# A graph attention kernel: the step loops of all engines written out as straight programs

## The chip, the cores and the metric

The kernel runs on one core of one Trainium2 chip. The metric is the time of the whole kernel on the device, in microseconds; before the change it is the median of three runs.

## The reference, cut to what matters

One graph attention layer over 8 graphs of 2048 nodes with 256 features, a residual and a layer norm:

```python
# x: (8, 2048, 256) f32, adj: (8, 2048, 2048) int32, W: (256, 256), a: (512, 1)
Wh = einsum('bnd,od->bno', x, W)
s1, s2 = Wh @ a[:256, 0], Wh @ a[256:, 0]
e = leaky_relu(s1[:, :, None] + s2[:, None, :], 0.2)
e = where(adj > 0, e, -9e15)
y = x + einsum('bij,bjd->bid', softmax(e, axis=-1), Wh)
out = (y - mean(y)) / sqrt(var(y) + 1e-5)      # over the 256 features
```

## The kernel before, in words

The work is a chain of 128 steps: 8 batches (graphs) of 4 groups of 4 steps. A group is 512 query rows, a step 128 of them. All engines go through the same steps, each with a program of its own, and they meet at semaphores alone. In step `s` (group `G`, column `c` of it):

- TensorE (PE) makes the attention output of 128 rows: 16 key tiles with three matmuls each (L506, L508, L510: the products of the fp16 halves of the weights `w` and the values `v`), 48 matmuls of 257 columns into `acc`. Ahead of them, in the same step, it does a share of the next batch's projection: the transposes of an x tile (L447, `x_tile`), and six matmuls of L487 into `ps_w` for the tile of 16 steps later. In every other step it transposes packed adjacency words (L455, `code_pair`).
- VectorE (DVE) folds and packs the adjacency bits, unpacks them after the transpose (L762, L765), makes the attention weights of the next group (L780, four a step), the low halves of the projection (L676, L829), and, for the rows that PE finished, the division, the residual (L708) and the moments (L714, L720).
- ScalarE (ACT) turns the adjacency words into bytes (L624), copies and scales the projection (L593, L610 to L616), normalises finished rows (L577) and stores them.
- GpSimd (POOL) makes the inverse standard deviation (L415 to L422) and packs words for the weights.
- SyncE (SP) issues the loads: adjacency quarters of 1 MB (L299), x for the projection (L328), x for the residual (L341), and rows of s1 (L321). Each waits for the buffer that it writes to be free.

At the end DVE checks whether all intermediate values lay in the range for which this scheme holds (the verdict, L852 to L864). Every engine reads the verdict and, where it is bad, runs `general()`, a slow general path with loops of its own; with these inputs it is jumped over.

Each engine's program has a function `group(b, gp, gpar, par)` that emits four steps, and `run` (L264) emits all groups. For PE, DVE, ACT and POOL `run` writes out batches -1 (the projection of batch 0 alone) and 0; batches 1 to 6 are a loop, and batch 7 is written out again. The outer loop has three rounds of two batches, `par` telling which of two `v` buffers is read. For each `par` an inner loop has two rounds, whose body is two groups (eight steps). So a batch is written once in the code as eight steps, which run twice. SP has a loop of the same form over batches 0 to 5 (L346 to L350). In the loops the wait values and addresses are made from the loop's registers (`wait` at L260; `known` for SP, L284). In the looped groups the class `At` (L235) can't know at build time which step it is in, so every condition such as `self.xpose = not last or self.s + 17 < STEPS` is taken as true there. On DVE, `chain` counts the links of `dve_chain`; `chain.round` sets its base from the loop's registers, with 12 links a group.

Of the kernel before, what the change touches and what calls it, by code (L numbers as in the profile page):

```python
# [67 lines left out]
def gat_kernel(nc, x, adj, W, a, out):  # L68
    B, N, D = x.shape
# [4 lines left out]
    GN = N // GR  # L74
# [6 lines left out]
    GROUPS = B * GN  # L81
# [7 lines left out]
    with ExitStack() as ctx:  # L89
# [170 lines left out]
        def wait(eng, s, value):  # L260
            if not isinstance(value, int) or value > 0:
                eng.wait_ge(s, value)

        def run(eng, group):  # L264

            for g in range(2 * GN):
                group(g // GN - 1, g % GN // 2, g % 2, 1 - g // GN)
            with eng.Fori(0, (B - 2) // 2) as pair:  # L270
                for par in (1, 0):
                    with eng.Fori(0, 2) as gp:
                        for gpar in range(2):
                            group(pair * 2 + (2 - par), gp, gpar, par)
            for g in range(GN):
                group(B - 1, g // 2, g % 2, 1)

        @block.sync
        def _(sp):
# [4 lines left out]
            def known(*values):  # L284


                for value in values:
                    if not isinstance(value, int):
                        sp.compute_val(value)

            def x_rows(X):
                return xf[bass.ds(X * GR, GR), :].rearrange("(c p) d -> p c d", p=P)

            def load_quad(X, c, masks):

                src = adjf[bass.ds(X * GR, GR), c * QC:(c + 1) * QC].rearrange("(p r) j -> p r j", r=R)
                known(src.offset * 4, masks)
                wait(sp, mask_ok, masks)
                sp.dma_start(adj_q[:, c], src).then_inc(adj_in[c], 16)  # L299
# [12 lines left out]
            def group(b, gp, gpar, par):  # L312
                G = b * GN + gp * 2 + gpar
                static = isinstance(G, int)
                if not static or -1 <= G < GROUPS - 2:

                    src = s1_dram[bass.ds(G + 2, 1), :].broadcast_to([P, GR])
                    known(src.offset * 4, 32 * b + 16 * gp + 32, G * 4 + 4)
                    wait(sp, s1_out[gpar], 32 * b + 16 * gp + 32)
                    wait(sp, w_ok, G * 4 + 4)  # L320
                    sp.dma_start(s1r[:, gpar], src).then_inc(s1_in[gpar], 16)  # L321

                if not static or 0 <= G <= GROUPS - 5:

                    src = x_rows(min(G + 5, GROUPS - 1) if static else G + 5)
                    known(G * 4 + 16, src.offset * 4)
                    wait(sp, xT_ps, G * 4 + 16)
                    sp.dma_start(xg[:, (gpar + 1) % 2], src).then_inc(x_in[(gpar + 1) % 2], 16)  # L328
                for c in range(4):
                    X, slot = (G + 2, 3) if c == 0 else (G + 3, c - 1)  # L330
                    if not static or G >= -1 and X < GROUPS:

                        load_quad(X, slot, G * 4 + c + 8)
                    if c == 1 and (not static or -1 <= G < GROUPS - 1):

                        src = x_rows(G + 1)
                        known(src.offset * 4, G * 4 + B0)
                        wait(sp, bn_ok, G * 4 + B0)
                        if static and G < 1:
                            sp.wait_ge(xT_ps, G * 4 + 16)  # L340
                        sp.dma_start(xr[:, (gpar + 1) % 2], src).then_inc(xr_in[(gpar + 1) % 2], 16)  # L341


            for g in range(GN):
                group(-1, g // 2, g % 2, 1)
            with sp.Fori(0, (B - 2) // 2) as pair:  # L346
                for par in range(2):
                    with sp.Fori(0, 2) as gp:
                        for gpar in range(2):
                            group(pair * 2 + par, gp, gpar, par)  # L350
            for g in range(2 * GN):
                group(B - 2 + g // GN, g % GN // 2, g % 2, g // GN)

            def general():

# [292 lines left out]
        def _(dve):  # L648
# [17 lines left out]
            chain = Count()  # L666
# [66 lines left out]
            def first_mask(slot):  # L733

                dve.wait_ge(adj_in[slot], 16)
                nc.vector.tensor_scalar(
                    bytes_of[:, slot * QC * R:(slot + 1) * QC * R].rearrange("p (j r) -> p r j", r=R),
                    adj_q[:, slot], 0, 1.0, ALU.is_gt, ALU.mult).then_inc(mask_ok, 1)

            def fold(pair, half):  # L740

                wait(dve, mask_ok, pair * 2 + 2)
                nc.vector.scalar_tensor_tensor(out=quarters[:, half, 0::2], in0=quarters[:, half, 1::2],
                                               scalar=bits[:, 1:2], in1=quarters[:, half, 0::2],
                                               op0=ALU.logical_shift_left, op1=ALU.bitwise_or).then_inc(folded, 1)
# [23 lines left out]
            def neighbours(c, first):  # L769

                wait(dve, words_ok, first + c + 1)
                return link(nc.vector.tensor_scalar(cq[:, c % 2], words[:, bass.ds((first + c) * TQ, TQ), 1],
                                                    1.0, None, ALU.mult))
# [9 lines left out]
                                                          op0=ALU.max, op1=ALU.mult)  # L783
                last.then_inc(w_ok, 1)

            per_group = 4 * 3
            seen = {}

            def group(b, gp, gpar, par):
                static = isinstance(b, int) and isinstance(gp, int)  # L790
                G = b * GN + gp * 2 + gpar
                if not static or G == GROUPS - GN:
                    chain.round(seen["start"] + (G - GN) * per_group)
                for c in range(4):
                    at = At(b, gp, gpar, c, par)
                    s, n, m, i = at.s, at.s + 16, at.s + 4, c % 2
                    t = at.gp * 8 + gpar * 4 + c
                    rows = Finish(at)
                    if at.first_masks:
                        first_mask(at.first_masks - 1)  # L800
                    if rows.on:
                        rows.divisor()
                    if at.fold:
                        fold(at.G * 2 + (c + 5) // 2, (c + 5) // 2 % 2)
                    if at.xpose:
                        x_low(1 - i, n + 1)
                    if at.fold:
                        pack(at.G * 2 + (c + 5) // 2, (c + 5) // 2 % 2)
                    if rows.on:
                        rows.residual()  # L810
                    if at.split:

                        first = (at.b + (at.gp if gpar else 0)) * GN if not static else (at.G + 1) // GN * GN
                        quad = neighbours(c, first)
                        unpack(c, at.G * 2 + 2 + c // 2, m)
                    if rows.on:
                        rows.moments()
                        rows.variance()
                        rows.check()
                    if at.split:  # L820
                        if c == 0:

                            wait(dve, s1_in[1 - gpar], 32 * at.b + 16 * at.gp + 16 * ((gpar + 1) // 2) + 16)
                        weights(c, m, 1 - gpar, quad)
                    if at.proj:

                        vt = v[:, 1 - par, bass.ds(t, 1), :, :].rearrange("p o k d -> p (o k) d")
                        wait(dve, hi_ok, n + 1)
                        nc.vector.scalar_tensor_tensor(out=vt[:, LO, 0:DV], in0=ps_w[i][:, NX:NX + DV],  # L829
                                                       scalar=dj[:, i:i + 1], in1=vt[:, HI, 0:DV],  # L830
                                                       op0=ALU.mult, op1=ALU.subtract).then_inc(lo_ok, 1)
                    if at.first_fold is not None:
                        fold(at.first_fold, at.first_fold)
                        pack(at.first_fold, at.first_fold)
                    if at.first_quad is not None:
                        quad = neighbours(at.first_quad, 0)
                        unpack(at.first_quad, at.first_quad // 2, at.first_quad)
                        wait(dve, s1_in[0], 16)
                        weights(at.first_quad, at.first_quad, 0, quad)
                if static and G == GN - 1:  # L840
                    seen["start"] = chain.base + chain.n

            run(dve, group)
            rows = Finish(At(B - 1, 1, 1, 3, 1), back=0)
# [112 lines left out]
```

## Time and profile before

| | us |
|---|---|
| median of 3 runs | 872.05 (871.82 to 872.81) |
| the profiled execution, its own time | 874.03 |
| the profiled execution, its span from first to last instruction | 872.1 |

| engine | busy, share of the span | instructions |
|---|---|---|
| PE, matmuls | 828.1 us, 95% | 7316 |
| PE, weight loads | 724.4 us, 83% | 7316 |
| DVE | 782.2 us, 90% | 2014 |
| ACT | 546.1 us, 63% | 775 |
| POOL | 157.3 us, 18% | 582 |

The times of rows are microseconds from the start of the span. Register, branch, semaphore and DMA-issuing instructions don't count as busy. The chain of work that ended last is followed back from the last instruction, at each piece to what released it; "issue" in it is time in which an engine waited for nothing that the profile shows. The queues q1 and q10 carry the kernel's own transfers, the queues q8 and q14 instructions.

### The profile page before, as it was taken

The numbers are of one execution on the slowest core, as the hardware profiler recorded it, in microseconds if no ns is written. First come the engines' busy times: TensorE is split into PE (matmuls) and PEld (weight loads), VectorE is DVE, ScalarE is ACT, GpSimd is POOL, SyncE is SP. The second block draws the span as 40 slices with busy tenths as digits, with TensorE's granted clock in tenths as the row PEclk, the third lists the DMA queues.
The fourth block names the chain that finished last, engine by engine and source line by source line (L and its number), as shares of the span: only waits on it lengthen the run. The fifth ranks groups of instructions, "written<-read, shape, count | busy, mean of one in ns | idle before, by whom it ended". The sixth has DMA issues, their size and how long they took to land.

```text
span 872.1 us, 22454 instructions
## 1 busy us (share of the span) xinstructions
PE 828.1 (95%) x7316; PEld 724.4 (83%) x7316; DVE 782.2 (90%) x2014; ACT 546.1 (63%) x775; POOL 157.3 (18%) x582
## 2 busy tenths in 40 slices
PE   5579999999999999799999999979999999999996
PEld 4368888888888888588888888868888888888885
DVE  4888999999999999689999989979999999999972
ACT  4476666767676676466767666757666676766411
POOL 0001121211212121111211212111212121122221
PEclk9769999999999999899999999999999999999999
DMA  9999999999999999879999999978999999999300
GB/s 319 148 241 269 216 227 232 267 263 230 242 220 230 239 258 254 195 163 225 268 255 233 247 194 249 224 240 227 218 257 206 255 244 261 242 235 244 133 26 25
DMA packets 141032, 194.48 MB, mean 223 GB/s; under 512 B 21536, under 2 KB 71456, under 8 KB 140960
## 3 DMA queue, kind: packets, MB, share of 16 engines
q1 hardware_dynamic: 107168, 176.70, 80.7%
q10 hardware_dynamic: 33792, 16.85, 7.3%
q8 instruction: 42, 0.69, 0.4%
q14 instruction: 30, 0.25, 0.1%
HBM read 176.69 MB, written 16.84 MB: 222 GB/s over the span
## 4 chain that ended last, share of the span: by engine, by line
PE 89%; DMA 2%; issue 1%; DVE 1%; SPq 0%; ACT 0%
PE acc L508 26%; PE acc L510 25%; PE acc L506 25%; PE ps_w L487 9%; PE ps_x L447 3%; DMA xg<-in_x 2%; PE ps_c L455 2%; DVE w L780 0%; SPq L299 0%; ACT mask L624 0%; SPq L321 0%; DVE yb L708 0%; DVE in_range L855 0%; DVE st L714 0%; DVE all_ok L858 0%
## 5 line engine op out<-in xcount | busy, mean ns | idle before, releaser
L508 PE MATMUL acc<-v,w 128*128 128x257 f16 x2048 | 563.8, 275 | 0.0
L506 PE MATMUL acc<-v,w 128*128 128x257 f16 x2048 | 559.4, 273 | 0.0
L510 PE MATMUL acc<-v,w 128*128 128x257 f16 x2048 | 557.1, 272 | 1.3 <-issue 1.3
L780 DVE SCALAR_TENSOR_TENSOR w<-s1r,cq,ps_e 128x512 f32<-128x512 f32 x512 | 348.0, 742 | 2.7
L624 ACT ACTIVATE mask<-adj_q,consts 128x2048 uint8<-128x2048 int32 x124 | 321.2, 2590 | 3.1 <-DMA adj_q<-in_adj 1.4
L506 PEld LDWEIGHTS acc<-v,w 128*128 128x128 f16 x2048 | 198.7, 97 | 32.4 <-issue 1.6
L510 PEld LDWEIGHTS acc<-v,w 128*128 128x128 f16 x2048 | 202.3, 99 | 26.7
L508 PEld LDWEIGHTS acc<-v,w 128*128 128x128 f16 x2048 | 199.5, 97 | 26.1
L577 ACT ACTIVATE yb<-yb,nb,rs 128x256 f32<-128x256 f32 x128 | 76.9, 601 | 113.0 <-POOL nb L422 108.4
L593 ACT ACTIVATE xT<-ps_x 128x256 f16<-128x256 f32 x128 | 49.1, 384 | 155.9 <-PE ps_x L447 150.6
L415 POOL TENSOR_TENSOR ve<-mv,consts 128x1 f32<-128x1 f32 x128 | 24.3, 190 | 526.7 <-DVE mv L720 522.3
L487 PE MATMUL ps_w<-wt_hl,xT 128*128 128x259 f16 x768 | 112.8, 285 | 0.0
L765 DVE TENSOR_SCALAR ps_e<-ps_c,bits 128x256 int32<-128x256 int32 x192 | 98.8, 545 | 0.0
L487 PEld LDWEIGHTS ps_w<-wt_hl,xT 128*128 128x128 f16 x768 | 77.8, 101 | 11.1
L676 DVE SCALAR_TENSOR_TENSOR xT<-ps_x,xT 128x256 f16<-128x256 f32 x129 | 54.1, 420 | 27.7 <-ACT xT L593 21.0
L418 POOL TENSOR_TENSOR rs<-ve,consts 128x1 f32<-128x1 f32 x128 | 70.3, 549 | 12.0
L829 DVE SCALAR_TENSOR_TENSOR v<-ps_w,dj,v 128x257 f32 (+1 forms) x128 | 61.7, 482 | 7.0 <-ACT v L616 7.0
L708 DVE SCALAR_TENSOR_TENSOR yb<-acc,rd,xr 128x256 f32<-128x256 f32 x128 | 61.1, 477 | 0.5
L616 ACT ACTIVATE v<-ps_w,dj 128x257 f32 (+1 forms) x128 | 61.3, 479 | 0.0
L610 ACT ACTIVATE dj<-ps_w,consts 128x1 f32<-128x1 f32 x128 | 33.5, 262 | 43.9 <-PE ps_w L487 42.6
L447 PE MATMUL ps_x<-ident,xg 128*128 128x128 f32 x242 | 48.1, 282 | 8.5 <-DVE xT L676 5.3
L700 DVE RECIPROCAL rd<-acc 128x1 f32<-128x1 f32 x128 | 20.7, 162 | 37.0 <-PE acc L510 26.5
(63 smaller groups left out, 417.9 us busy)
## 6 DMA issues: line engine op xcount, KB each, us to landing
adj_q<-in_adj SPq DMA_DIRECT2D x128, 1024.0 KB, 11.3
xr<-in_x SPq DMA_DIRECT2D x34, 512.0 KB, 13.6
out_y<-yb ACTq DMA_DIRECT2D x32, 512.0 KB
xg<-in_x SPq DMA_DIRECT2D x31, 512.0 KB, 7.8
s1r<-s_rows SPq DMA_DIRECT2D x31, 256.0 KB, 7.9
s_rows<-words ACTq DMA_DIRECT2D x32, 2.0 KB
w_sb<-in_L_gnn_W SPq DMA_DIRECT2D x1, 256.0 KB, 2.7
a_sb<-in_L_gnn_a SPq DMA_DIRECT2D x1, 2.0 KB, 2.5
```

Of the source, the lines that this page charges most:

```text
L418: nc.gpsimd.tensor_tensor(rs[:, i:i + 1], ve[:, i:i + 1], consts[:, 1:2], ALU.pow).then_inc(pool_chain, 1)
L447: mm = pe.transpose(ps_x[:, kb * P:(kb + 1) * P], rows[:, u // 4, u % 4, kb * P:(kb + 1) * P], ident[:])
L487: mm = pe.matmul(ps_w[c % 2][:, 0:NM], xT[:, c % 2, xp, kb, :], wt_hl[:, wp, kb, :], start=(kb == 0 and xp + wp == 0), stop=(kb == KB - 1 ...
L506: mm = pe.matmul(out, w_half[:, gpar, t, HIGH, c * P:(c + 1) * P], v[:, par, t, HI, 0:DV], start=(t == 0), stop=False)
L508: mm = pe.matmul(out, w_half[:, gpar, t, HIGH, c * P:(c + 1) * P], v[:, par, t, LO, 0:DV], start=False, stop=False)
L510: mm = pe.matmul(out, w_half[:, gpar, t, LOW, c * P:(c + 1) * P], v[:, par, t, HI, 0:DV], start=False, stop=(t == NT - 1))
L577: nc.scalar.activation(yb[:, slot, c], yb[:, slot, c], ACT.Identity, bias=nb[:, c % 2:c % 2 + 1], scale=rs[:, c % 2:c % 2 + 1]).then_inc(o ...
L616: nc.scalar.activation(vt[:, HI, 0:DV], bank[:, NX:NX + DV], ACT.Identity, scale=dj[:, i:i + 1]).then_inc(hi_ok, 1)
L624: nc.scalar.activation(bytes_of[:, slot * QC * R:(slot + 1) * QC * R].rearrange("p (j r) -> p r j", r=R), adj_q[:, slot], ACT.Sign, bias=c ...
L765: last = nc.vector.tensor_scalar(edge_words[:, i], codeT[:, c // 2], bits[:, k:k + 1], bits[:, 0:1], ALU.logical_shift_right, ALU.bitwise_and)
L780: last = nc.vector.scalar_tensor_tensor(out=w[:, slot, c * TQ + j], in0=s1r[:, slot], scalar=cq[:, c % 2, j:j + 1], in1=edge_bytes[:, j * ...
L829: nc.vector.scalar_tensor_tensor(out=vt[:, LO, 0:DV], in0=ps_w[i][:, NX:NX + DV], scalar=dj[:, i:i + 1], in1=vt[:, HI, 0:DV], op0=ALU.mult ...
```

## The change

All engines' step loops are removed: `run` and SP's program emit all groups of batches -1 to 7 one after the other with integers for `b`, `gp`, `gpar` and `par`. With integers, all wait values and addresses are constants, and the conditions of `At` are known for each step. DVE's `chain` counts on without a new base. The loops in `general()`, behind the verdict, stay.

```diff
@@ run, for PE, DVE, ACT and POOL
-            for g in range(2 * GN):
-                group(g // GN - 1, g % GN // 2, g % 2, 1 - g // GN)
-            with eng.Fori(0, (B - 2) // 2) as pair:
-                for par in (1, 0):
-                    with eng.Fori(0, 2) as gp:
-                        for gpar in range(2):
-                            group(pair * 2 + (2 - par), gp, gpar, par)
-            for g in range(GN):
-                group(B - 1, g // 2, g % 2, 1)
+            for g in range((B + 1) * GN):
+                group(g // GN - 1, g % GN // 2, g % 2, (g // GN + 1) % 2)
@@ SP
-            for g in range(GN):
-                group(-1, g // 2, g % 2, 1)
-            with sp.Fori(0, (B - 2) // 2) as pair:
-                for par in range(2):
-                    with sp.Fori(0, 2) as gp:
-                        for gpar in range(2):
-                            group(pair * 2 + par, gp, gpar, par)
-            for g in range(2 * GN):
-                group(B - 2 + g // GN, g % GN // 2, g % 2, g // GN)
+            for g in range((B + 1) * GN):
+                group(g // GN - 1, g % GN // 2, g % 2, (g // GN + 1) % 2)
@@ DVE
-            per_group = 4 * 3
-            seen = {}
-
             def group(b, gp, gpar, par):
                 static = isinstance(b, int) and isinstance(gp, int)
                 G = b * GN + gp * 2 + gpar
-                if not static or G == GROUPS - GN:
-                    chain.round(seen["start"] + (G - GN) * per_group)
...
-                if static and G == GN - 1:
-                    seen["start"] = chain.base + chain.n
```

## Rows read from the trace of the kernel before

**Rows 1.** The page: busy time, share of the span and instructions of each engine.

```profile
PE 828.1 (95%) x7316; PEld 724.4 (83%) x7316; DVE 782.2 (90%) x2014; ACT 546.1 (63%) x775; POOL 157.3 (18%) x582
```

**Rows 2.** The page: the chain that ended last, shares by engine.

```profile
PE 89%; DMA 2%; issue 1%; DVE 1%; SPq 0%; ACT 0%
```

**Rows 3.** The chain in order of time: start, duration, what; undisturbed steps.

```profile
107.12 0.67 PE ps_w L487 x6
...
119.76 0.67 PE ps_w L487 x6
...
157.66 0.67 PE ps_w L487 x6
...
208.16 0.67 PE ps_w L487 x6
...
258.67 0.67 PE ps_w L487 x6
```

**Rows 4.** The chain in order of time, around 359 us.

```profile
353.31 0.67 PE ps_w L487 x6
359.30 6.45 issue
...
366.86 1.30 PE ps_w L487 x6
...
375.11 0.67 PE ps_w L487 x6
```

**Rows 5.** The chain in order of time, around 570 us.

```profile
564.55 0.67 PE ps_w L487 x6
570.54 3.42 issue
...
577.83 1.28 issue
...
582.37 0.67 PE ps_w L487 x6
```

**Rows 6.** DMA queues from 57.2 to 157.6 us: packets, MB, share of 16 engines.

```profile
q8 instruction: 6, 0.10, 0.4%
```

**Rows 7.** DMA queues from 208.1 to 258.6 us, the whole list.

```profile
q1 hardware_dynamic: 6626, 11.04, 88.9%
q10 hardware_dynamic: 2112, 1.05, 9.0%
q14 instruction: 1, 0.01, 0.0%
```

**Rows 8.** DMA queues from 359.3 to 376 us.

```profile
q8 instruction: 3, 0.05, 1.3%
```

**Rows 9.** Who waited for whom, whole span: us in total, times, longest.

```profile
PE ps_c L455 <- issue: 9.9, 2, 6.4
...
PE ps_x L447 <- DMA xg<-in_x: 1.4, 2, 1.2
...
ACT mask L624 <- DMA adj_q<-in_adj: 1.4, 1, 1.4
...
PE acc L510 <- issue: 1.3, 1, 1.3
```

**Rows 10.** Busy by stretch: PE, PEld, DVE, ACT, POOL; granted clock, DMA share, GB/s.

```profile
157.66:208.16 50.50, 50.50 (x458) 44.74 (x457) 48.19 (x125) 34.70 (x48) 9.78 (x36) 1.00 0.94 240
...
353.31:375.11 21.80, 15.35 (x116) 12.56 (x115) 12.55 (x34) 8.48 (x12) 2.65 (x10) 0.84 0.71 197
564.55:582.37 17.82, 13.11 (x117) 11.06 (x115) 12.45 (x33) 8.68 (x12) 2.65 (x10) 1.00 0.83 242
```

**Rows 11.** The chain in order of time, x transposes of step 111.

```profile
771.60 0.22 PE ps_x L447 x2
```

**Rows 12.** The chain in order of time, the end.

```profile
864.24 0.18 DVE rd L700
...
867.83 0.16 DVE verdict L864
```

## The prediction

> **What bounds the kernel now.** I read the page first. TensorE (PE) shows matmuls for 95% of the span and VectorE (DVE) is busy for 90% [rows 1]; these shares alone don't say which of the two sets the pace. The chain of work that ended last does: 89% of it is PE, 2% DMA, and 1% is "issue", time in which an engine waited for nothing that the profile shows [rows 2]. So the kernel is bound by PE from step to step, and 1% of the span, some 9 us, stands there without a cause. The reader is to look for those 9 us.
>
> The chain in order of time gives the beat. The six projection matmuls of L487 run once a step, so the distance of two such entries is a step's length on PE. Undisturbed, two steps take 119.76 - 107.12 = 12.64 us, and eight steps take 50.54, 50.50 and 50.51 us in a row [rows 3]. I then went through the chain for entries that break this beat, and after the first 76 us there are two places. Around 359 us, two steps last 375.11 - 353.31 = 21.80 us instead of 12.63, with an "issue" of 6.45 us between [rows 4]. Around 570 us, two steps last 582.37 - 564.55 = 17.82 us, with "issue" of 3.42 and 1.28 us [rows 5]. Every other step of the 128 keeps the beat.
>
> Where are these places in the program? The looped part covers batches 1 to 6, that is steps 16 to 111, in three rounds of the outer loop of two batches (32 steps, 202 us) each. The looped part of the steps begins at about 157 us, so the second round begins at about 359 us and the third, 202 us and a first pause of 9 us later, at about 570 us. The pauses are the two back edges of the outer loop. The inner loop's back edges (208, 309, 420 us and so on) show no pause, nor does the entry at 157 us: 208.16 lies in the middle of eight-step distances of 50.50 and 50.51 us [rows 3].
>
> The list of DMA queues says why. q8 and q14 are the queues that carry instructions. In the stretch from 57 to 158 us, which is written out already, q8 moves 6 packets of 16 KB in 100 us [rows 6]. In the second pass of an inner loop, 208 to 259 us, q8 doesn't occur at all [rows 7], although PE ran 50 us of the same work: that code was at hand. In the 17 us behind the first outer back edge there are 3 packets at once [rows 8]. So the outer loop's jump goes back to code that is no longer at hand, and PE stands still until it has been fetched again. The waits of the span agree: PE's line L455, the first after the jump, waited 9.9 us in 2 times for "issue", and L510 once 1.3 us, in the middle of a run of matmuls that need no new data, where the block behind the first wasn't there yet [rows 9].
>
> The Trainium skill, "Runtime: NRT & Kernel Launch", section "Instruction fetch mechanics", states that prefetch is sequential and that a taken branch to a target outside the resident window must wait for a fetch; the trace agrees, with 6.45 and 3.42 us.
>
> **The change part by part.** *The outer loop goes, on all engines.* PE's two back edges are worth their whole excess over the beat, not the "issue" alone: 21.80 - 12.63 = 9.17 us at the first and 17.82 - 12.63 = 5.19 us at the second [rows 3 to 5]. At the first, 6.45 us are the standstill; the rest is that PE's clock had fallen by the time it ran again: the six matmuls of L487 take 1.30 us there where they take 0.67 elsewhere [rows 4], and the granted clock over these two steps is 0.84, from 1.00 before [rows 10]. Without the standstill there is no reason for the clock to fall, so I count this as gained too. Sum: **-14.36 us**. DVE, ScalarE (ACT) and GpSimd have pauses of their own at these points; they lie beside PE's and free nothing more.
>
> *What is late next in these places?* When PE's pause goes, DVE, ACT and the loads of adj must hold the beat through. Everywhere else they do: in the eight steps from 157.66 us DVE is busy for 48.19 of 50.50 us and DMA for 0.94 [rows 10], and PE doesn't wait. ScalarE waits for a load of adj 1.4 us in the whole span, once [rows 9]. So nothing is late next, and the cost of the cover is nil. It is thin, though: two to three us in 50 on DVE.
>
> *The inner loop goes.* Its back edges cost nothing that shows, and so their removal brings 0.
>
> *Waits for constants instead of registers, no register arithmetic.* The stretch from 107.12 to 157.66 us is written out in the kernel before and has constants; the next two eight-step stretches are looped and have registers. 50.54 against 50.50 and 50.51 us [rows 3]: on PE the registers cost nothing, since their arithmetic runs on the sequencer beside the matmuls. On the other engines it lies beside PE. I take 0; if anything the looped steps are 0.03 us quicker in eight, or 0.4 us in 96, and this is the upper bound of what straight fetching costs on the way.
>
> *Code is fetched throughout.* The second passes of the inner loops, 48 steps, now fetch too. By rows 6 that is 6 packets in 16 steps, about 18 more, each with 0.4% x 16 engines x 100.4 us / 6 = 1.07 us of one engine's time: 19 us of 16 x 870, nothing for the loads. For PE it matters only if a packet comes late; in the written-out stretch none did. I take 0, with 0.4 us (above) as the bound where all come in time; late packets are a rival below.
>
> *One step of projection for nothing.* At step 111 the loop also transposed an x tile of a batch that doesn't exist; with integers the condition is known, and its two transposes go: 0.22 us on PE [rows 11], where PE sets the beat. The ACT copy and the DVE subtraction behind them lie beside PE. **-0.22 us**.
>
> *SyncE (SP).* Its program loses the loop from batch 0 on, with the arithmetic for addresses ahead of each DMA. Its order stays, so each load has the same loads ahead of it. The one place where PE waits for a load after the start is an xg load behind adj, 1.4 us in 2 times in all [rows 9]. If SP issues it earlier, up to 1.4 us could go; but a transfer behind others in a full queue doesn't land earlier because it is queued earlier. I take 0 and keep -1.4 for the range.
>
> *The tail.* From the last matmuls to the end, 864.24 to 872.1, is DVE's last rows and the verdict [rows 12], and a jump over the general path in each engine. It stays; where the code's blocks end may shift the jump's fetch by about a us either way.
>
> **Sum.** 872.1 - 14.36 - 0.22 = 857.5 us of span. The profiled execution's own time, 874.03 us, is 1.93 above its span and 1.98 above the median of the runs, 872.05. I take the same difference off the median: 872.05 - 14.58 = **857.5 us**. With the bounds of the unknowns: -1.4 (SP) and -0.5 (tail) give 855.6, and +0.4, +1 for the tail and +0.8 for the spread of the runs give 859.7.
>
> **Rivals.** *A: one packet comes late somewhere in the straight program.* The pauses would not all go: one is traded for another of 3.4 to 5.2 us, 861 to 863 us. For it: q8 shares the 16 engines with loads that keep them 94 to 98% busy [rows 7, 10]. Against it: the written-out stretches, 57 to 158 and 778 to 864 us, have none.
>
> *B: every fetch shows a little.* If each of the some 13 to 18 additional packets stopped PE for its 1.07 us, 14 to 19 us would come back, and the time would be about 872, unchanged. The same section of the Trainium skill says that crossing a 16 KiB boundary is "mostly hidden", and "mostly" would allow for this. Against it: the eight steps before 157.66 have three to four fetches and are 0.04 us longer than the looped ones.
>
> *C, on the other side: fetching becomes the bound.* The place is the 48 steps that ran from code at hand; the mechanism is that PE empties its code faster than packets come through the full queues. The price of one late packet is that of a back edge, 5.19 us without the fall of the clock and 9.17 with it. From three late packets on (15.6 against 14.6 us) the kernel is slower; four of the smaller kind give 872.05 - 14.6 + 20.8 = 878 us. For it: the late second packet at 577.83 us [rows 5]. Against it: that one followed a jump, when nothing had been read ahead; six in a row beside the same loads came in time [rows 6].
>
> *D: DVE or the loads can't hold the beat without the two breaks* in which they catch up. After the pauses DMA is at 0.71 and 0.83 [rows 10]: it did catch up. Price: some us, 859 to 862. Against it: 283 us, from 76 to 359, without a break and without drift.
>
> **How the numbers follow.** The forecast, 855.6 to 859.7, gets 0.84; A 0.05, D 0.04, B 0.03 and C 0.04. The range is that of the forecast with the lower part of A and D: 855.6 to 860.8. A measurement here can tell about 0.2%, 1.7 us, from no change. Forecast, A and D are faster: 0.93; B is the same: 0.03; C slower: 0.04.
>
> **What would show it.** In the changed kernel's profile the chain has no "issue" entries in the middle of the span, eight steps take 50.5 us from 76 us to the end of batch 6, the granted clock stays 1.00 from there on, and q8 has some 55 to 60 packets. A break of the beat together with a q8 packet shows A or C; a beat of 51 us and more with no break shows B; PE waiting for DVE or a load shows D. The prediction is wrong if PE stands still at step 48 or 80 with no jump there, since the pauses then had another cause.

## The result, and the profile after

The kernel takes 858.82 us, the median of 6 runs (858.32 to 860.48), beside 872.01 us for the kernel before (6 runs, 871.55 to 873.10). The ratio is 0.984, 95% interval 0.9825 to 0.9857: 13.2 us less. The profiled execution's own time is 859.41 us, its span 857.6 us. Where some of a kernel's runs on one chip took over 1.5% more than its fastest run (chip C below), the medians and ranges hold all runs, and the ratios leave those out.

The line numbers after the loops are smaller: L473 is L487 of before, L433 is L447, L441 is L455, L492 to L496 are L506 to L510, L292 is L299, L321 is L328.

The page of the kernel after, parts 1, 3 and 4 (busy time; the instruction queues with packets, MB and share; the chain by engine), answering to [rows 1, 2]:

```profile
PE 824.4 (96%) x7314; PEld 723.2 (84%) x7314; DVE 772.8 (90%) x2013; ACT 535.8 (62%) x774; POOL 158.0 (18%) x582
...
q8 instruction: 58, 0.95, 0.5%
q14 instruction: 37, 0.30, 0.1%
...
PE 88%; DMA 4%; DVE 1%; SPq 1%; ACT 0%; issue 0%
```

"Issue" has gone from 1% of the chain to 0%, and "DMA" from 2% to 4%. PE has two matmuls less, the two x transposes of step 111, and q8 carries 58 packets in place of 42.

The chain in order of time, kernel after, where the two pauses were (start, duration, what), answering to [rows 4, 5], and eight undisturbed steps, to [rows 3]:

```profile
119.04 0.67 PE ps_w L473 x6
...
156.94 0.67 PE ps_w L473 x6
...
207.44 0.67 PE ps_w L473 x6
...
257.95 0.67 PE ps_w L473 x6
...
352.59 0.67 PE ps_w L473 x6
...
365.21 0.67 PE ps_w L473 x6
371.64 0.67 PE ps_w L473 x6
...
555.54 0.67 PE ps_w L473 x6
...
568.16 0.67 PE ps_w L473 x6
```

The two steps from 352.59 take 12.62 us where they took 21.80, and those from 555.54 take 12.62 where they took 17.82. Eight steps take 50.50 and 50.51 us, now with all code fetched on the way. The two places as stretches, kernel after (the first almost three steps long, the second two; busy of PE, PEld, DVE, ACT, POOL; granted clock, DMA share, GB/s), answering to [rows 10]:

```profile
352.59:371.43 18.84, 18.84 (x172) 16.72 (x171) 18.36 (x48) 12.71 (x18) 3.91 (x14) 1.00 0.99 282
555.53:568.17 12.64, 12.64 (x117) 11.20 (x115) 12.11 (x33) 8.48 (x12) 2.67 (x10) 1.00 0.95 286
```

One stop of PE has come instead, around 403 us. The chain there, and the waits of the whole span (us, times, longest), kernel after:

```profile
384.68 18.74 DMA xg<-in_x
...
403.56 0.41 PE ps_x L433 x2
403.97 0.67 PE ps_w L473 x6
```

```profile
PE ps_x L433 <- DMA xg<-in_x: 2.5, 3, 1.5
```

A load of x for the projection took 18.74 us, and PE's transposes waited for it. From 371.64 to 403.97 there are five steps, 32.33 us; by the beat they would be 31.47. In [rows 9] the same wait was 1.4 us in 2 times. Of the 2.5 us, 1.8 are at the start, at 74 us, and 0.7 are the new stop at 403 us.

The account between the two profiled executions: the first pause -9.18, the second -5.20, the transposes of step 111 -0.22, the earlier start of the beat (119.04 against 119.76 in [rows 3]) -0.72, the new wait +0.86, together -14.46; the spans differ by 872.1 - 857.6 = 14.5 us. The -0.72 is no part of the change's mechanism: the load of x for which PE waits at the start landed at 74.17 us here and at 74.89 in the kernel before, but also at 74.18 in another execution of the kernel before (E0 below).

### The profile page after: what moved, and what is told of

Read it like the earlier page. It is cut to its first block, busy times and chain, and to the rows that moved or that the text cites. A ratio compares the mean times of both kernels' runs of the same rounds, so it can differ in the third digit from the quotient of the medians.

```text
span 857.6 us, 19474 instructions
## 1 busy us (share of the span) xinstructions
PE 824.4 (96%) x7314; PEld 723.2 (84%) x7314; DVE 772.8 (90%) x2013; ACT 535.8 (62%) x774; POOL 158.0 (18%) x582
## 4 chain that ended last, share of the span: by engine, by line
PE 88%; DMA 4%; DVE 1%; SPq 1%; ACT 0%; issue 0%
PE acc L494 25%; PE acc L496 25%; PE acc L492 25%; PE ps_w L473 8%; DMA xg<-in_x 4%; PE ps_x L433 3%; PE ps_c L441 1%; DVE w L766 1%; SPq L292 0%; ACT mask L610 0%; SPq L314 0%; DVE ps_e L751 0%; DVE yb L694 0%; DVE st L700 0%; DVE xT L662 0%
## 5 line engine op out<-in xcount | busy, mean ns | idle before, releaser
L492 PE MATMUL acc<-v,w 128*128 128x257 f16 x2048 | 559.0, 273 | 0.0
L496 PE MATMUL acc<-v,w 128*128 128x257 f16 x2048 | 557.1, 272 | 0.0
L496 PEld LDWEIGHTS acc<-v,w 128*128 128x128 f16 x2048 | 202.2, 99 | 26.2
L492 PEld LDWEIGHTS acc<-v,w 128*128 128x128 f16 x2048 | 198.6, 97 | 30.1
L473 PE MATMUL ps_w<-wt_hl,xT 128*128 128x259 f16 x768 | 112.5, 285 | 0.0
L473 PEld LDWEIGHTS ps_w<-wt_hl,xT 128*128 128x128 f16 x768 | 77.7, 101 | 11.0
L810 DVE SCALAR_TENSOR_TENSOR v<-ps_w,dj,v 128x257 f16<-128x257 f32 x128 | 61.5, 481 | 7.6 <-ACT v L602 7.6
L602 ACT ACTIVATE v<-ps_w,dj 128x257 f16<-128x257 f32 x128 | 61.2, 478 | 0.0
L433 PE MATMUL ps_x<-ident,xg 128*128 128x128 f32 x240 | 47.6, 281 | 9.8 <-DVE xT L662 5.6
L700 DVE BATCH_NORM_STATS2 st<-yb 128x6 f32<-128x256 f32 x128 | 53.6, 418 | 0.2
```

The costliest lines, as they stand in the source:

```text
L433: mm = pe.transpose(ps_x[:, kb * P:(kb + 1) * P], rows[:, u // 4, u % 4, kb * P:(kb + 1) * P], ident[:])
L473: mm = pe.matmul(ps_w[c % 2][:, 0:NM], xT[:, c % 2, xp, kb, :], wt_hl[:, wp, kb, :], start=(kb == 0 and xp + wp == 0), stop=(kb == KB - 1 ...
L492: mm = pe.matmul(out, w_half[:, gpar, t, HIGH, c * P:(c + 1) * P], v[:, par, t, HI, 0:DV], start=(t == 0), stop=False)
L496: mm = pe.matmul(out, w_half[:, gpar, t, LOW, c * P:(c + 1) * P], v[:, par, t, HI, 0:DV], start=False, stop=(t == NT - 1))
L602: nc.scalar.activation(vt[:, HI, 0:DV], bank[:, NX:NX + DV], ACT.Identity, scale=dj[:, i:i + 1]).then_inc(hi_ok, 1)
```

## The experiments

The runs of one chip are compared with the kernel before on the same chip. The chips differ, as its medians show.

| chip | kernel | median us (lowest to highest) | ratio to before, 95% interval |
|---|---|---|---|
| A | before, 19 runs | 873.74 (872.21 to 877.10) | |
| A | E0, before again | 873.51 (871.29 to 880.10) | 1.0009 (0.9988 to 1.0029) |
| A | E1, PE alone written out | 862.04 (861.36 to 863.05) | 0.9876 (0.9858 to 0.9893) |
| A | E2, all but PE written out | 873.80 (871.33 to 876.82) | 1.0002 (0.9988 to 1.0016) |
| A | E3, inner loops stay | 859.12 (857.46 to 859.65) | 0.9832 (0.9813 to 0.9851) |
| B | before, 7 runs | 876.30 (875.04 to 881.04) | |
| B | after | 863.61 (861.44 to 864.73) | 0.9839 (0.9798 to 0.9880) |
| B | E5, one back edge | 865.79 (865.14 to 866.36) | 0.9858 (0.9817 to 0.9899) |
| B | E6, PE and DVE written out | 862.64 (860.31 to 866.58) | 0.9839 (0.9791 to 0.9886) |
| B | E7, after with early xg | 858.50 (857.75 to 858.81) | 0.9775 (0.9734 to 0.9815) |
| C | before, 23 runs | 878.17 (873.37 to 887.03) | |
| C | E4, outer loop stays | 881.11 (875.77 to 891.24) | 1.0023 (0.9995 to 1.0051) |
| C | E8, before with early xg | 873.77 (872.16 to 877.76) | 0.9956 (0.9934 to 0.9977) |
| C | after | 863.59 (858.41 to 871.29) | 0.9810 (0.9759 to 0.9861) |
| C | E7 again | 857.72 (857.01 to 858.23) | 0.9754 (0.9711 to 0.9796) |

**E1 and E2: whose loop is it?** `run` gets a switch for each engine; what is written out uses the new lines, what is looped the old ones. In both, the two x transposes of step 111 stay.

```diff
-        def run(eng, group):
+        def run(eng, group, straight):
+            if straight:
+                for g in range((B + 1) * GN):
+                    group(g // GN - 1, g % GN // 2, g % 2, (g // GN + 1) % 2)
+                return
...
-            run(pe, group)
+            run(pe, group, True)      # E1; in E2 False, and True for pool, act, dve, and SP as in the change
```

> Only PE's program is written out; DVE, ACT, POOL and SP keep both loops. Theory F (PE's fetch behind its own outer back edge is the loss): PE has no issue entries at steps 48 and 80; what can remain is that DVE and ACT still pause for 3 to 4 us at their own back edges and have 2 to 3 us of slack in eight steps, so 859 to 864 us. Rival O (the loss comes from the other engines' loops or their register arithmetic, and PE only waits for them): near 872 us.

> The reverse: PE keeps both loops, all other engines are written out. Theory F: both pauses stay on PE, 870.5 to 872.5 us. Rival O: near 859 us.

With PE alone written out 11.7 us of the time go; with all others written out and PE looped nothing goes. (E2's 873.80 lies above the 870.5 to 872.5 expected, but so does the kernel before on this chip, 873.74.) The queue q8 follows PE's program alone: it has 58 packets in E1 and 42 in E2. The chain of E2 at the two back edges (L484 is L487 of before):

```profile
354.54 0.67 PE ps_w L484 x6
360.53 5.09 issue
...
374.30 0.67 PE ps_w L484 x6
...
563.75 0.67 PE ps_w L484 x6
569.74 3.46 issue
...
582.25 0.67 PE ps_w L484 x6
```

The excess over 12.63 us is 7.13 and 5.87 us: PE's own pauses, without any loop on the engines beside it. Rival O has fallen. E1 stays 2.9 us above E3 on the same chip. In its profile the beat breaks twice: three steps, 19.05 us in the kernel after (352.59 to 371.64), take 20.44 us from 352.32 and 20.41 from 555.79, 2.75 us more in all. The waits of E1 (L459 is L455 of before, L769 is L765, L704 is L700), and its chain at the first back edge:

```profile
DVE rd L704 <- issue: 8.1, 3, 3.9
...
PE ps_c L459 <- DVE ps_e L769: 4.8, 3, 2.5
```

```profile
358.89 0.40 DVE v L833
359.29 3.45 issue
362.74 0.04 DVEq L274
```

DVE stands still for 3.45 us, and the first thing after it is on the line of the outer loop (L274 there). PE waits for DVE's unpacking in 3 places for 4.8 us; in the kernel after it does in 1 place, the start, for 2.5.

**E6: is that DVE?** PE and DVE written out, ACT, POOL and SP looped.

> PE and DVE written out; ACT, POOL and SP keep the loops. With PE alone written out, 2 breaks of 1.4 us stayed at steps 49 and 81, beside DVE's idle time of 3.9 us for issue. Theory D (these are DVE's own fetches at its back edges, which PE's pause covers in the kernel before): the breaks go, and the time is 1.5 to 3 us under that with PE alone, 859 to 860.5 us. Rival A (they are those of ACT or SP): the breaks stay, 862 us.

The waits of E6:

```profile
PE ps_c L459 <- DVE ps_e L769: 2.5, 1, 2.5
```

The two waits have gone, and the beat has no break behind 76 us, so theory D holds by the trace. The time, 860.31 to 866.58, doesn't tell, and its median lies above the 859 to 860.5 expected. The profiled execution, its fastest, waits 1.5 us for an xg load at the start; that such waits made the other runs longer is likely, but those have no trace.

**E3, E4 and E5: which jumps?** E3 writes out the outer loop, E4 the inner loops, on all engines; E5 writes out batches 1 and 2 and leaves two rounds.

```diff
-            with eng.Fori(0, (B - 2) // 2) as pair:
+            for pair in range((B - 2) // 2):             # E3, and the same for SP
...
-                    with eng.Fori(0, 2) as gp:
+                    for gp in range(2):                  # E4, and the same for SP
...
-            for g in range(2 * GN):
+            for g in range(4 * GN):                      # E5, with one more pair written out on SP too
...
-            with eng.Fori(0, (B - 2) // 2) as pair:
+            with eng.Fori(1, (B - 2) // 2) as pair:
```

> On all engines the outer loop is written out and the inner loops stay, six of them, each with a body of eight steps that runs twice, with register waits. Theory F: the body is still at hand at the inner back edge, so no pause on PE, 858.5 to 859.5 us, and fewer instruction packets on q8 than in the fully written-out kernel (some 40 against 58). Rival L (every back edge or the register arithmetic costs something): six back edges stay, and with half of the gain or less 864 us and more.

> The inner loops are written out and the outer loop stays, in all engines: a body of 32 different steps that runs three times, so two back edges as before, at steps 48 and 80, with twice the code between. Theory F (what counts is that the target of a jump back is no longer at hand, however far away it is): both pauses stay, 870 to 874 us, and q8 has about 58 packets as in the written-out kernel. Rival L (the inner loops or the number of jumps cost it): well under 868 us.

> Batches 1 and 2 are written out too, so the outer loop has two rounds and one back edge, at step 80 (about 562 us), in all engines. Theory F (the price is per outer back edge): one break of the beat of 5 to 9 us, at step 80 alone, and 864 to 868 us. Rival L (the price is of the loop as such or of its registers, not of the jump back): the beat is not broken, or breaks at the loop's entry at step 48 as well.

E3 has the whole gain with six back edges and all registers left in the loops, and q8 carries fewer packets than before the change:

```profile
q8 instruction: 37, 0.61, 0.3%
```

E4 keeps both pauses. Its chain:

```profile
361.84 0.67 PE ps_w L487 x6
367.83 4.78 issue
...
381.66 0.67 PE ps_w L487 x6
...
571.11 0.67 PE ps_w L487 x6
577.10 4.74 issue
...
590.38 0.67 PE ps_w L487 x6
```

The excess is 7.19 and 6.64 us. Its time is outside the expected 870 to 874, as is that of the kernel before on this chip; the ratio to it is that of no change. It has 64 packets on q8, not the 58 expected: it goes through the same steps as the written-out kernel, and six more packets come with the two jumps; whether they are code fetched ahead for nothing or fetched twice, no trace tells. E5 has one break, where its one back edge is:

```profile
554.69 0.67 PE ps_w L487 x6
560.68 5.30 issue
...
574.94 0.67 PE ps_w L487 x6
```

20.25 - 12.63 = 7.62 us. Its time is inside the 864 to 868 expected. So the price is that of each outer back edge, not of looping.

**E0 and the kernel after again: why 13.2 and not 14.6?** Both unchanged.

> The looped kernel of before once more, unchanged, for a second profiled execution. Theory S (the profiled execution of before lay above the median because its two pauses were longer than usual): the spans of its runs lie near 870 us, and where a profile has such a span the excess of the steps around the two outer back edges is 12 to 13 us in sum, not 14.4. Rival R (the pauses are always 14.4 us, and the written-out kernel loses 1.3 us elsewhere): the excess is 14.4 us again in a profile with a span near 870.

> The written-out kernel once more, beside the looped one on the same chip, with a second profile. Theory S (the pauses of the looped kernel vary from run to run, the written-out kernel's time doesn't): its runs spread by less than those of the looped kernel, and the difference of the medians lies between 12.5 and 15 us. Rival R (the written-out kernel has a loss of its own of some 1.3 us against the forecast): the profile shows a stop of PE beside a packet of q8. What both expect: any stop of PE after 76 us is a wait for an xg load, 0 to 2 us in all.

The chain of E0 at its two back edges:

```profile
352.58 0.67 PE ps_w L487 x6
358.57 5.07 issue
364.75 1.30 PE ps_w L487 x6
372.37 0.67 PE ps_w L487 x6
...
561.82 0.67 PE ps_w L487 x6
567.80 3.42 issue
571.88 0.76 PE ps_w L487 x6
579.74 0.67 PE ps_w L487 x6
```

19.79 - 12.63 = 7.16 and 17.92 - 12.63 = 5.29 us: 12.45 us, in a span of 869.5 us. The first execution had 14.36 in 872.1. The pauses vary by 2 us, and theory S holds for this execution. The other half of S, that the written-out kernel's time doesn't vary, is wrong: on chip B its runs spread over 3.3 us, on chip C over 8.6 without the longest. On chip B the looped kernel's runs spread over 6.0 us, so the lesser spread that S expected is there, and the medians differ by 12.7 us, inside the 12.5 to 15. In its profile on chip B PE has no stop beside a packet of q8 after the start, so R has fallen too; what it has is one wait for xg of 2.6 us, at the start, where the load landed at 76.78 us; behind it the beat has no break.

**E7 and E8: the xg loads.** SP issues the load of xg for the next group ahead of the last adjacency quarter of this group, no longer behind it and behind s1r. E7 does it in the written-out kernel, E8 in the looped one.

```diff
-                if not static or 0 <= G <= GROUPS - 5:
-                    src = x_rows(min(G + 5, GROUPS - 1) if static else G + 5)
-                    known(G * 4 + 16, src.offset * 4)
-                    wait(sp, xT_ps, G * 4 + 16)
-                    sp.dma_start(xg[:, (gpar + 1) % 2], src).then_inc(x_in[(gpar + 1) % 2], 16)
                 for c in range(4):
+                    if c == 3 and 0 <= G + 1 <= GROUPS - 5:
+                        src = x_rows(min(G + 6, GROUPS - 1))
+                        wait(sp, xT_ps, G * 4 + 20)
+                        sp.dma_start(xg[:, gpar], src).then_inc(x_in[gpar], 16)
```

> The written-out kernel, with each load of xg issued by SP one step earlier, ahead of the group's last adjacency quarter instead of behind it and behind the load of s1r. Theory X (PE's stops of 1.2 to 1.5 us at 73 us and 0.7 us at 403 us are xg loads that queue behind adjacency loads): both go, and the time is 1 to 2 us under the written-out kernel's. Rival B (an earlier issue only moves the wait to the adjacency quarter behind it, or the start is bound otherwise): the same time within 0.5 us, with ACT's L610 waiting for adj instead.

> The written-out kernel with early xg loads, again, in more rounds beside the written-out kernel on the same chip. Theory X: 1 to 5 us under it, and a smaller spread of the runs. Rival B: within 0.5 us of it.

> The written-out kernel a third time, in more rounds, beside the same with early xg loads: 12 to 15 us under the kernel before.

> The looped kernel of before with the xg loads issued one step earlier, as in the run named e7. Theory X (the early xg load is worth the wait at 73 us and occasional ones, whatever the loops): 1 to 3 us under the kernel before, with both pauses still there. Rival W (the xg wait became longer by the writing out alone): no difference to the kernel before.

On both chips every run of E7 is faster than every run of the kernel after, by 5.1 us in the median on chip B and 5.9 on chip C (3.6 without the longest run of the kernel after), and its runs lie within 1.3 us on each chip. On chip B that is well over the 1 to 2 us expected. The kernel after itself lies 14.6 us under the kernel before on chip C, inside the 12 to 15 expected, or 16.8 without the longest run of each. The profiled execution of the kernel after on chip C is that longest run, 871.29 us; its waits, and its chain at the longest of them:

```profile
PE ps_x L433 <- DMA xg<-in_x: 8.7, 4, 4.4
```

```profile
388.39 21.46 DMA xg<-in_x
...
410.39 1.11 PE ps_w L473 x6
418.46 0.67 PE ps_w L473 x6
```

The load took 21.46 us, and the matmuls behind the stop run slower for a while (1.11 us for six, with a granted clock of 0.72 from 409.90 to 416.00): the same picture as behind a back edge. In E7's two profiles no matmul waits for an xg load, at the start or later, which is what theory X said; how much time that frees it had too small. In E8 the early loads bring 4.4 us, more than the 1 to 3 expected, with the pauses still there, so the waits for xg are not made by the writing out. The profile of E4, which is looped, shows such waits too:

```profile
PE ps_x L447 <- DMA xg<-in_x: 7.1, 3, 3.7
```

One of them ends at 233 us, ahead of the first back edge, and E2 has one of 1.5 us at 278 us. E8's profiled execution, one of the longer ones at 877.3 us, still waits 2.0 us for xg, at the start: the load was issued at 49.73 us, 8 us earlier than in the kernel before, and landed at 75.21, no earlier than the 74.89 there.

## Why the prediction was right or wrong

**The pauses are PE's fetch behind the outer back edge: shown.** E2 has them with PE alone looped, E1 and E3 don't have them, E5 has one for its one back edge. That it is the fetch, and not another cost of the jump, can be read from the times of q8's packets:

| kernel | PE stands still, us | q8 packet on its way, us |
|---|---|---|
| before | 359.3 to 365.7 | 362.8 to 363.7 |
| before | 570.5 to 574.0 | 569.8 to 571.8 |
| E0 | 358.6 to 363.6 | 360.5 to 361.6 |
| E0 | 567.8 to 571.2 | 568.0 to 569.0 |
| E5 | 560.7 to 566.0 | 562.7 to 563.8 |

Each time PE goes on some 2 us after the packet is done, and so it is in the two pauses each of E2, E4 and E8: 1.8 to 2.2 us in all eleven. The later the packet, the longer the pause, which is why the pauses differ; why a packet comes sooner or later is open. The "3 packets at once" of the prediction weren't at once: they began at 362.8, 368.5 and 372.5 us, and PE stood still for the first alone. "The inner loop's removal brings 0" is shown by E3, "waits for constants bring 0" by E3 too, which keeps the register waits, and by 50.50 and 50.51 us for eight steps after.

**The term of -14.36 us.** It came out as -9.18 and -5.20 between the two profiled executions. That the spans also differ by the forecast 14.5 us is in part luck: the -0.72 of the start, which the prediction didn't have, all but cancels the +0.86 of the new wait. And the term is the size of one execution. A second one had 12.45 us, others 13.0 (E2) and 13.8 (E4). The prediction took the whole difference of 14.58 off the median of 872.05, although the execution that it was read from took 874.03. Between the profiled executions the times differ by 14.62, between the medians by 13.2; the forecast, 857.5 us, was 1.3 us low. That the six runs of before had shorter pauses than the profiled one is likely from E0, but those runs have no trace, so how the 1.3 us divide between shorter pauses and waits for xg stays open.

**The clock behind the standstill** was counted as gained, and it was: 1.00 through both places. What a standstill costs in clock isn't fixed: over the two steps around it the granted clock is 0.84 and 1.00 in the kernel before, 0.83 and 0.90 in E0, and the second pause has 3.42 us of "issue" in both.

**"DVE, ACT and GpSimd have pauses that lie beside PE's": right, with a limit.** As long as PE stands still itself, they cost nothing. With PE alone written out DVE's come out, at 2.3 us of waits and 2.75 us of the beat in all.

**"Nothing is late next" and SP "0": this step failed.** The prediction took the wait for xg as one at the start, of at most 1.4 us, that could only shrink. It came to 2.5 us with a new one in the middle, 0.7 us, which cost 0.86 us of the beat. Loads are what stops PE in the written-out kernel, as the prediction's rival D said: 2.6 us in one execution on chip B, all at the start, and 8.7 in the longest on chip C, 6.6 of them later. But D's reason, that the breaks in which the loads catch up are gone, isn't borne out: E4 and E2 have such stops at 233 and 278 us, with PE looped and ahead of the first break. The size of that wait differs from chip to chip and from run to run, and the prediction had one execution of one chip. The reason given, that a load queued earlier doesn't land earlier, fits the start of E8 (75.21 us against 74.89), but it doesn't make the term 0: E7 changes the order of the loads, and the waits go.

**Rivals A, B and C.** q8 has 58 packets, within the 55 to 60 of the forecast, and no profile of the kernel after shows PE standing still for one. Beside the stop at 403 us there is a packet, from 402.6 to 403.7, but PE goes on at 403.56, when xg has landed and the packet hasn't. In one profile of E7 PE stopped for 0.4 us in the middle of a run of matmuls, 1.1 us after a packet was done; whether that packet was late is open. The sentence of the Trainium skill's "Runtime: NRT & Kernel Launch", "Instruction fetch mechanics", that crossing a block is mostly hidden, agrees with the trace. The DMA queues of the kernel after from 208.1 to 258.6 us:

```profile
q8 instruction: 3, 0.05, 0.4%
```

In [rows 7] q8 doesn't occur in this stretch, and the eight steps take 50.51 us in both kernels.

## What to carry to other kernels

Read a loop's price at its back edges: look in the chain for "issue" at the period of the loop and for a packet of the instruction queue shortly before it ends, and count the slower clock after the standstill with it. A loop whose body stays at hand (here the inner one, eight steps) costs nothing and needs no writing out; it was enough to remove the two long jumps. When such a pause goes, look at the waits for loads that are left: they are in the looped kernels too, and putting one kind of load ahead of others was worth 3.6 us and more here. Take the size of a pause from more than one execution.

## What was not expected of the hardware

PE ran the inner body of eight steps a second time without a packet on q8 [rows 7], but behind the jump back over code of 16 steps it stood still until a packet had come. A jump back over twice as much code (E4) cost 7.19 and 6.64 us, within the 5.19 to 9.17 us of the kernel before. The DMA issues in the page of the kernel after (times issued, KB, median us to landing) give for xg:

```profile
xg<-in_x SPq DMA_DIRECT2D x31, 512.0 KB, 9.0
```

One of these loads took 18.74 us, and one on chip C 21.46; issuing them ahead of one adjacency quarter and the load of s1r was worth 5.1 us on chip B and 3.6 to 5.9 on chip C, against 12.7 and more for the loops. It isn't that the loads then take less time: in E7's profile the median from issue to landing is 14.7 us, the longest 25.1, and no matmul waits for one.
